# Eight layers in one program: Silu in place of Tanh and a product in the test-time learner, two DMA queues for the rotary loads, norms carried across layers, and a rewritten spiking layer

### Which function is being tuned?

```python
for attn, ffn in blocks:                     # eight sublayers in all
    x = x + _layernorm(attn(_layernorm(x)))
    x = x + _layernorm(ffn(_layernorm(x)))

# L0 ffn: layernorm, causal depthwise conv of 3 taps, then q, k, v
q = q * cos + _rotate_half(q) * sin
k = k * cos + _rotate_half(k) * sin          # attention and experts follow

# L1 ffn: spiking neurons, five steps
y = jnp.square(jax.nn.relu(x @ W_fc.T)) @ W_proj
def step(mem, _):
    reset = spike_fn(mem - 1.0)              # spike_fn(u) = (u > 0)
    mem_new = 0.9 * mem + y - reset * 1.0
    return mem_new, spike_fn(mem_new - 1.0)
out = sum(spikes) / 5

# L3 attn: a small network is trained by 256 steps of gradient descent, one per position
def loss_fn(params, k_t, v_t):
    return jnp.mean((silu(k_t @ W1 + b1) @ W2 + b2 - v_t) ** 2)
params = params - LR * grad(loss_fn)(params, k_t, v_t)
out = silu(q @ W1 + b1) @ W2 + b2
```

### Which lines change?

- Learner: ACT computes Silu straight into the tiles `a` and `A` where it made tanh(h/2) and DVE then formed (tanh + 1) h; tanh is still made once per iteration, for the derivative. The factors 2 and 4 move into the constants. The 16 chunks are written out instead of looped over, and the wait for the updated W2 moves behind the start of the next chunk.
- Rotary stage: the tables are the first transfer of their queue and are awaited later; the parts of k are issued by SP, those of q by ACT; both norms are applied by ACT instead of DVE.
- A layer computes the norm and the transposes of the next layer's first block, into one shared PSUM bank, while it finishes its own last block. This is done by the expert layer and by all later layers but the learner's core.
- Spiking layer: reset and count are one DVE instruction each; the current is read from PSUM, with a decayed copy in a PSUM tile; two buffers hold currents, counts and activations; the tail's norm is applied by ACT; GpSimd counts no spikes.

```diff
+    def carried_dve(self, dve):
+
+        dve.sem_inc(self.norm.var, 1)
+        dve.sem_inc(self.norm.done, 1)
+
+    def carried_pool(self, pool):
+        pool.sem_inc(self.norm.inv, 1)
+
+    def carried_pe(self, pe):
+        pe.sem_inc(self.turned, 1)
...
-        outer, inner = Norm(S, "outer"), Norm(S, "inner")
-        turnP = S.ps("turnP", [P, BL])
+        outer, inner = NormOnAct(S, "outer"), NormOnAct(S, "inner")
+        hn = S.sb("inner_out", [P, TB, P])
+        turnP = M.front_bank
...
+                sp.dma_start(rope[:, :, :], M.rope_in).then_inc(s_rope, 16)
                 for x, (dst, row) in enumerate(((M.KT, 1), (M.QT, 0))):
                     for e in range(2):
                         sp.dma_start(dst[SLOT * e + NTERM:SLOT * e + SLOT, :, :],
                                      M.pads[row:row + 1, :, :].broadcast_to([SLOT - NTERM, HP, T])).then_inc(M.s_pad, 16)
-                sp.dma_start(rope[:, :, :], M.rope_in).then_inc(s_rope, 16)
                 for i in range(NB):
-                    for x, dst, terms in ((1, M.KT, KTERMS), (0, M.QT, QTERMS)):
-                        sp.wait_ge(s_lo, 2 * i + x + 1 if x == 0 else 2 * i + 2)
-                        sp.wait_ge(s_mid, 2 * i + x + 1)
-                        for j, n in enumerate(terms):
-                            for e in range(2):
-                                sp.dma_start(dst[SLOT * e + D * j:SLOT * e + D * j + D, :, cols(i)],
-                                             part[SLOT * e:SLOT * e + SLOT, i % 2, x, n, :]).then_inc(M.s_ld[i], 16)
+                    sp.wait_ge(s_mid, 2 * i + 2)
+                    sp.wait_ge(s_lo, 2 * i + 2)
+                    for j, n in enumerate(KTERMS):
+                        for e in range(2):
+                            sp.dma_start(M.KT[SLOT * e + D * j:SLOT * e + D * j + D, :, cols(i)],
+                                         part[SLOT * e:SLOT * e + SLOT, i % 2, 1, n, :]).then_inc(M.s_ld[i], 16)
...
+                outer_apply(0)
+                inner_apply(0)
                 begin(0)
                 for i in range(NB):
+                    more = i + 1 < NB
+                    if more:
+                        outer_apply(i + 1)
                     if i >= 2:
                         act.wait_ge(M.s_ld[i - 2], N_LD)
...
+                    high(i, 0)
+                    act.wait_ge(s_vP, i + 1)
+                    act.wait_ge(s_zero, 1 if i < 2 else 2)
+                    act.copy(M.Vg[:, i * TB:(i + 1) * TB, :, 0:D],
+                             vP[:, :, :].rearrange("p t (h d) -> p t h d", h=H)).then_inc(s_v, 1)
+                    high(i, 1)
+                    if more:
+                        inner_apply(i + 1)
+                    middle(i, 0)
+                    middle(i, 1)
+                    if more:
                         begin(i + 1)
+                    act.wait_ge(s_mid, 2 * i + 1)
+                    act.wait_ge(s_lo, 2 * i + 1)
+                    for j, n in enumerate(QTERMS):
+                        for e in range(2):
+                            act.dma_start(M.QT[SLOT * e + D * j:SLOT * e + D * j + D, :, cols(i)],
+                                          part[SLOT * e:SLOT * e + SLOT, i % 2, 0, n, :]).then_inc(M.s_ld[i], 16)
...
                 outer.stats(dve, M, own, x_tile(0))
-                outer_apply(0)
-                inner.stats(dve, M, own, u_tile(0))
-                inner_apply(0)
-                dve.wait_ge(s_rope, 16)
+                inner_stats(0)
                 for i in range(NB):
                     more = i + 1 < NB
                     conv(i)
                     if more:
                         outer.stats(dve, M, own, x_tile(i + 1))
+                    if i == 0:
+                        dve.wait_ge(s_rope, 16)
                     rotate(i, 0)
                     rotate(i, 1)
+                    if more:
+                        inner_stats(i + 1)
                     split(i, 0)
-                    if more:
-                        outer_apply(i + 1)
+                    split(i, 1)
                     low(i, 0)
-                    split(i, 1)
-                    if more:
-                        inner.stats(dve, M, own, u_tile(i + 1))
                     low(i, 1)
-                    if more:
-                        inner_apply(i + 1)
...
+        coming = Front(S, M.front_bank, hT=M.front_bank)
...
+                            if e == 2 and c == 2 and not more:
+                                coming.stats(dve, M, own, 0)
+                            if e == 3 and c == 0 and not more:
+                                coming.apply(dve, M, own, 0)
...
+                front.carried_pe(pe)
+                hidden(0)
+                for i in range(NB):
+                    front.pe(pe, M, i + 1)
+                    if i + 1 < NB:
                         hidden(i + 1)
+                    down(i)
...
-                def neurons(own, i):
+                        dve.tensor_tensor(a[:, i % 2, c, :], r[:, c, :], hP[c][:, :], ALU.mult).then_inc(s_a, 1)
+
+                def neurons(i):
                     dve.wait_ge(s_cur, i + 1)
-                    c = cnt[:, :, :].rearrange("p j f -> p (j f)")
-                    m0, m1 = mem[:, 0, :], mem[:, 1, :]
-                    own(dve.tensor_scalar(c, cur[:, :], 1.0, None, ALU.is_gt))
-                    own(dve.scalar_tensor_tensor(m1, cur[:, :], 0.9, cur[:, :], ALU.mult, ALU.add))
-                    own.wait()
-                    dve.sem_inc(s_spk, 1)
+                    y0 = current[:, i % 2, :]
+                    y = yP[i % 2][:, :, :].rearrange("p j f -> p (j f)")
+                    c = cnt[:, i % 2, :, :].rearrange("p j f -> p (j f)")
+                    own(dve.scalar_tensor_tensor(leakP[:, :], y, 0.9, y0, ALU.mult, ALU.add))
+                    own(dve.tensor_scalar(c, y, 1.0, None, ALU.is_gt))
+                    own.wait()
                     for n in range(1, STEPS):
-                        former = c if n == 1 else spk[:, (n - 1) % 2, :]
-                        if n > 1:
-                            own(dve.scalar_tensor_tensor(m1, m0, 0.9, cur[:, :], ALU.mult, ALU.add))
-                            own.wait()
-                        own(dve.tensor_tensor(m0, m1, former, ALU.subtract))
+                        former = y0 if n == 1 else mem[:, (n - 1) % 2, :]
+                        m = mem[:, n % 2, :]
+                        own(dve.scalar_tensor_tensor(m, former, 1.0, leakP[:, :], ALU.is_gt, ALU.subtract, reverse1=True))
                         own.wait()
-                        if n == STEPS - 1:
-                            dve.sem_inc(s_used, 1)
-                        if n > 2:
-                            dve.wait_ge(s_cnt, i * (STEPS - 2) + n - 2)
-                        own(dve.tensor_scalar(spk[:, n % 2, :], m0, 1.0, None, ALU.is_gt))
+                        if n + 1 < STEPS:
+                            own(dve.scalar_tensor_tensor(leakP[:, :], m, 0.9, y, ALU.mult, ALU.add))
+                        own(dve.scalar_tensor_tensor(c, m, 1.0, c, ALU.is_gt, ALU.add))
                         own.wait()
-                        if n < STEPS - 1:
-                            dve.sem_inc(s_spk, 1)
-                    dve.wait_ge(s_cnt, i * (STEPS - 2) + STEPS - 2)
-                    own(dve.tensor_tensor(c, c, spk[:, (STEPS - 1) % 2, :], ALU.add))
-                    own.wait()
-                    dve.sem_inc(tail.y, 1)
-
...
+                    dve.sem_inc(s_used, 1)
+
+                front.carried_dve(dve)
+                front.stats(dve, M, own, 1)
+                front.apply(dve, M, own, 1)
+                for i in range(NB + 1):
+                    if i < NB:
+                        squares(i)
+                    if i > 0:
+                        neurons(i - 1)
+                        tail.stats(dve, M, own, lambda j: cnt[:, (i - 1) % 2, j, :])
+                    if i + 2 <= NB:
                         front.stats(dve, M, own, i + 2)
                         front.apply(dve, M, own, i + 2, after=i + 2)
...
+                    if i > 0:
+                        x = M.X[:, (i - 1) * TB:i * TB, :]
+                        dve.wait_ge(tail.done, i)
+                        own(dve.tensor_tensor(x, x, added[:, :, :], ALU.add))
...
+        def chunks(eng, NI, body):
+
+            if NI == QUICK:
+                for c in range(NCH):
+                    body(c)
...
                 if s.first:
                     act.wait_ge(s_hb, c0 + c + 1)
-                    act.activation(tT[:, :], hb[:, :], ACT.Tanh, scale=0.5).then_inc(s_tT, 1)
+                    act.wait_ge(s_diff, c0 + c + 1)
+                    act.activation(s.ae[:, 0, :], hb[:, :], ACT.Silu).then_inc(s_aT, 1)
                 else:
                     act.wait_ge(s_hT, s.q + 1)
-                    act.activation(tT[:, :], b_(hTP), ACT.Tanh, scale=0.5).then_inc(s_tT, 1)
```

(112 more changed lines are left out.)

240 lines of the change are left out of this document (110 added, 130 removed).

### Where does the old version spend its time?

How to read it: one execution, slowest core, us unless ns; L and a number is a source line. 1 busy time by engine, 2 the same in 40 slices (tenths; PEclk the granted TensorE clock), 3 DMA queues, 4 the chain that set the end, 5 groups by cost and what they waited for, 6 DMA issues and landing times. The chain is left out here.

```text
span 1901.0 us, 26102 instructions
## 1 busy us (share of the span) xinstructions
PE 1300.9 (68%) x8946; PEld 750.1 (39%) x8946; DVE 1165.5 (61%) x2770; ACT 589.9 (31%) x1295; POOL 338.4 (18%) x390
## 2 busy tenths in 40 slices
PE   1332242789989976799969753577644888888757
PEld 0111121223333322466633332244433677777625
DVE  6888374899999910254433278668565666666544
ACT  1111010468877886122212120011112222222122
POOL 4555110000000000000001022233211222322311
PEclk9955565889999999699989877698857888888869
DMA  3000544000000001000000000000000000000000
GB/s 122 0 1 0 89 55 78 2 2 2 3 2 2 2 2 38 31 1 0 1 1 0 1 1 0 1 1 0 1 0 0 1 0 0 0 0 0 0 1 22
DMA packets 12714, 21.80 MB, mean 11 GB/s; under 512 B 1105, under 2 KB 11666, under 8 KB 12050
## 3 DMA queue, kind: packets, MB, share of 16 engines
q1 hardware_dynamic: 12626, 20.67, 5.0%
HBM read 13.12 MB, written 1.05 MB: 7 GB/s over the span
## 5 line engine op out<-in xcount | busy, mean ns | idle before, releaser
L1198 DVE TENSOR_REDUCE l1b_max_parts<-l1b_ringA 128x2 f32<-128x1024 f32 (+4 forms) x288 | 315.7, 1158 | 22.6 <-PE l1b_ringA L1036 14.8
L1148 ACT ACTIVATE l1b_probs<-l1b_ringB 128x512 f32<-128x512 f32 x384 | 208.4, 595 | 54.5 <-PE l1b_ringB L1065 50.0
L1127 PE MATMUL l1b_oP<-l1b_probs,l_v_ones 128*32 128x256 f32 (+2 forms) x2176 | 165.4, 394 | 6.7 <-ACT l1b_probs L1158 1.4
L161 PE MATMUL l_front_bank<-weights,l_front_out 128*128 128x128 f32 x96 | 21.5, 365 | 139.1 <-DVEq L183 81.8
L470 POOL TENSOR_TENSOR l_prod<-l_pr,l_qkv 128x2048 f32<-128x2048 f32 x16 | 86.2, 5388 | 71.2 <-ACT l_pr L425 71.2
L1465 DVE TENSOR_TENSOR l1d_act<-l1d_silu,l1d_vP 128x512 f32<-128x512 f32 x64 | 43.7, 687 | 76.2 <-ACT l1d_silu L1395 74.8
L1065 PE MATMUL l1b_ringB<-l_qT,l_kT 64*128 64x512 bf16 x384 | 77.0, 397 | 19.0 <-ACT l1b_probs L1148 15.1
L1036 PE MATMUL l1b_ringA<-l_kT,l_qT 64*128 64x512 bf16 x384 | 76.8, 409 | 12.2 <-DVE l1b_max_parts L1198 10.4
L1127 PEld LDWEIGHTS l1b_oP<-l1b_probs,l_v_ones 128*32 128x32 f32 x2176 | 48.3, 109 | 72.1 <-ACT l1b_probs L1148 39.0
L2611 ACT COPY l6b_E<-l6b_etP 128x128 f32<-128x128 f32 x80 | 21.2, 265 | 172.0 <-PE l6b_etP L2573 172.0
L1395 ACT ACTIVATE l1d_silu<-l1d_gP 128x512 f32<-128x512 f32 x64 | 38.2, 597 | 114.1 <-PE l1d_vP L1366 114.1
(11 more groups left out here) (414 smaller groups left out, 3008.4 us busy)
## 6 DMA issues: line engine op xcount, KB each, us to landing
l_kT<-l_parts SPq DMA_DIRECT2D x48, 64.0 KB
l_qT<-l_parts SPq DMA_DIRECT2D x48, 64.0 KB
weights<-in_w_dram SPq DMA_DIRECT2D x1, 2759.0 KB, 11.9
l1a_rope<-in_rope_dram SPq DMA_DIRECT2D x1, 2048.0 KB
l_expert_weights<-in_experts_w_dram SPq DMA_DIRECT2D x1, 2048.0 KB, 7.6
l_kT<-in_pads_dram SPq DMA_DIRECT2D x2, 512.0 KB, 9.4
l_qT<-in_pads_dram SPq DMA_DIRECT2D x2, 512.0 KB, 17.6
l_expert_weights<-in_experts_w_dram SPq DMA_DIRECT2D x1, 1024.0 KB, 9.6
```

Of the source, the lines that this page charges most:

```text
L1127: last = pe.matmul(oP[32 * j:32 * j + 32, a:b], M.Vg[:, kt, g * GH + j, :], PT[:, kt % TB, j, a:b], start=kt == 0, stop=kt == TB * qc + TB ...
L1148: last = act.activation(PT[:, k % TB, 2 * p + e, :], src[:, :], ACT.Exp, scale=scale)
L1198: dve.tensor_reduce(dst, src, AX.X, ALU.max).then_inc(s_max, 1)
```

### How fast was the old version?

| what | value |
|---|---|
| time, median of 3 runs (lowest to highest) | 1903.46 us (1898.97 to 1904.16) |
| profiled execution, its time and its span | 1902.73 us, 1901.0 us |
| busy: PE, PEld, DVE, ACT, POOL | 1300.9, 750.1, 1165.5, 589.9, 338.4 us |
| rotary stage, about 203 to 323 us | DVE busy 61.23, PE 31.19, ACT 16.04 us |
| spiking layer, about 1092 to 1195 us | DVE busy 81.17 us in the window 1092 to 1200 |
| learner, about 1474 to 1806 us | PE busy 270.83, DVE 200.66, ACT 69.62 us |

### What did the forecast say?

The prediction took each changed stage to be bounded by a chain of small instructions or transfers, not a full engine. Savings of 42 (learner), 22 (rotary), 23 (carried norms) and 16 us (spiking) sum to 103 us: 1800 us, range 1768 to 1835.

### What happened to the run time?

The kernel now needs 5.6% less time.

The kernel takes 1795.58 us (median of 4 runs, 1791.06 to 1799.57) where it took 1901.22 us beside it: a ratio of 0.9444, 95% interval 0.9412 to 0.9475. The profiled execution has a span of 1791.4 us.

What follows compares the result with a forecast made beforehand.

Steps and rivals of the forecast that it cites:

- the learner: Learner, 16 chunks: Silu, the loop's turn and the later W2 wait save 2.6 us a chunk, about 42 us.
- the spiking layer: Spiking layer: no GpSimd counting, one instruction less per step and its own carried norm save an estimated 16 us.
- the rotary stage: Rotary stage: tables loaded first, two queues for the last transfers and a shorter norm chain save 22 us.
- the carried norms: Layer starts: first norm and turn, 5.05 us in one layer, are spared; five layers give 23 us after added work.
- Silu removes a VectorE product from the chain of each iteration: Learner: the product after tanh and its hand-over leave the chain ahead of TensorE, 4 x 0.3 + 0.9 us a chunk.
- all 80 iterations at 3.16 us: Learner: the forecast's starting point, 80 iterations of about 3.16 us each.
- the moved wait and the loop together: Learner: the loop's turn and the later W2 wait give perhaps 0.5 us more a chunk.
- could add some: TensorE: its clock, lower after idle stretches, could add to the gain; no size given.
- loading the tables first: Rotary stage: the first convolution waits for the tables until 231.95 us, its tile is ready at 219.45; about 10 us.
- the shorter norm chain: Rotary stage: a shorter norm chain in three blocks gives some 4 us.
- The second queue: Rotary stage's end: SP issues k's, then q's last transfers, 7.83 us for the latter; two queues save that.
- The rival: Learner: 160 ScalarE table switches of 1283 ns between Silu and Tanh add 205 us, about 2000 us; slower given 0.02.

### Why the time was right, and why half of its reasons were not

**The total.** 1800 us was forecast, 103 us less; 1795.58 us was measured. The parts missed in both directions: 11 us too little for the learner, 6 too little for the spiking layer, 6 to 7 too much for the rotary stage (with what the attention gave back) and 4 too much for the carried norms. That they cancel in part is luck.

**Main cause: the learner, 53 of 110 us, by a wait that was moved and by TensorE's clock.** The forecast said that Silu removes a VectorE product from the chain of each iteration (34 of its 42 us). That step failed. With Tanh and the product put back, everything else kept, the kernel took 1802.89 us, 7 us more. The forecast also took all 80 iterations at 3.16 us, which makes 15.8 us of a chunk; a chunk took 20.48, and the other 4.7 us, in its first two iterations, had no term. With the learner as it had been, loops, Tanh and products, and only the wait for the updated W2 moved behind the start of the next chunk, it took 1795.95 us: as fast as with the whole change, 0.9443 of the time before (0.9422 to 0.9464). That one line takes a chunk from 20.48 to 17.12 us (in 14 of 15 steps). Of these 3.36 us,

- 0.67 us is the earlier start itself (2.79 to 2.12 us behind the last product of the chunk ahead);
- about 0.66 us is that VectorE's first instructions meet GpSimd's check of the former chunk at another moment: the product goes from 0.82 to 0.29 us and the one ahead of it from 0.66 to 0.54 us;
- about 2.0 us is TensorE's granted clock: in the first two iterations of a chunk it was 0.74 and 0.62 of 2.4 GHz, and it is 1.00 now. A second iteration goes from 4.17 to 3.15 us, the rest of the first from 2.60 to 1.60 us. Before, the clock was full up to 1516.05 us and at half from 1516.46 us on: it fell as TensorE came out of 1.31 us of idle time, and a second idle stretch of 0.85 us followed at the low clock. With the moved wait the two stretches are 0.64 and 0.28 us. The price of the clock shows once by itself: in one of the 15 chunks with the moved wait the clock fell all the same (0.74 over the first iteration), over idle times of 0.64 and 0.26 us, and that chunk's first iteration took 5.73 us instead of 4.73.

The forecast had 0.5 us per chunk for the moved wait and the loop together, and left the clock at "could add some". That is the term that was mis-sized: 0.5 us forecast, 3.36 us measured for the wait alone. That moving the wait keeps the clock up is shown by that run; why it stays up is not, as the length of an idle stretch alone does not decide it (last section).

**Why Silu adds almost nothing on top.** It does shorten the chain: middle iterations go from 3.16 to 2.84 us. But the last iteration grows from 2.92 to 3.14 us and the chunk's start from 4.73 to 4.95 us with the clock full and mostly 5.41 us where it falls, which it does in seven of 15 chunks. VectorE's instructions now fall into the time in which GpSimd checks the chunk. In the timeline of the kernel after, at a chunk's end and the next one's start:

```profile
1502.17 0.72 POOL L2693 TENSOR_TENSOR l6b_diff_before<-l6b_ae_before,l6b_ae 128x256 f32<-128x256 f32 x1 [10.94 <-DVE l6b_ae_last L2660]
1502.26 0.79 DVE L2664 SCALAR_TENSOR_TENSOR l6b_z<-l6b_A,l6b_w 128x128 f32<-128x128 f32 x1
...
1507.05 0.72 POOL L2703 TENSOR_TENSOR l6b_sizes<-l6b_sizes,l6b_square 128x256 f32<-128x256 f32 x1
1507.16 0.76 DVE L2662 SCALAR_TENSOR_TENSOR l6b_w<-l6b_A,l6b_tt 128x128 f32<-128x128 f32 x1
```

Each takes 0.28 to 0.29 us where GpSimd is quiet. What three iterations save, 0.96 us, is mostly given back: over 15 steps a chunk takes 17.00 us on average where the moved wait alone has 17.19. The edits also replace each other: with Silu and written-out chunks but the wait at its old place the kernel took 1798.4 us. So the moved wait is sufficient, not necessary; that a learner without any of the edits, beside the other layers' changes, would be as slow as before was not tried, and rests on the profile before. Writing the chunks out gave nothing that shows beside the moved wait: with loops the kernel took 1792.06 us. Silu alone and written-out chunks alone were not tried.

**Spiking layer, mechanism right as far as it was tried, 16 us forecast, 21.8 measured.** The forecast put the gain down to VectorE instructions that GpSimd's counting had stretched. Twelve additions on GpSimd, put back beside the new instructions in a tile that nothing reads, cost the layer 7.7 us: the counts, with both operands in SBUF, grew from 0.68 to 1.20 us, 6.2 us in all, while the decay step, with one operand in PSUM, stayed at 0.69 us beside the same additions. In the kernel before it was the decay and the subtraction that were stretched: 8 of 12 decay steps took 1.80 us and 4 of 12 subtractions 1.63, the others 0.69. The forecast read the 1430 ns of the decay as that of the overlapped ones; it is the mean of all twelve. With the subtraction's mean of 1005 ns, 12 x (0.74 + 0.31) = 12.6 us were lost to GpSimd, of which the forecast had named only the decay's part. The spared first norm (1092.61 to 1097.66 us before) is worth another 5 us; how the rest splits was not measured, and the kernel before without GpSimd's counting was not run. The Trainium skill says in "SBUF — State Buffer", Who interferes with whom, that a VectorE instruction with two SBUF inputs contends with a GpSimd instruction that reads SBUF, and one with at most one SBUF input, outside the two-port performance modes, does not. By that rule the PSUM operand is what protects the decay step; the trace agrees, 0.69 us beside 1.20 us.

**Rotary stage, 22 us forecast, and 22.4 us earlier, but 7.5 us given back in the attention.** Of the three terms, loading the tables first gave 13.6 us (first convolution at 218.34 instead of 231.95 us; 10 forecast) and the shorter norm chain 9.5 us (three block periods of 51.1 us in all instead of 60.6; 4 forecast). The second queue, for which 8 us were forecast, gave nothing: with all transfers on SyncE's queue again the kernel took 1794.64 us. That step failed because the transfers themselves, and not their issuing, set the pace: from the first to the last they took 81.9 us with two queues, 79.2 us with one and 77.2 us before, with the DMA engines at a busy share of 0.57 each time. Where two queues issue at once, the twelve issues of one take 8.5 to 12.5 us. The attention then starts sooner and waits for the transfers: with one queue it started 6.3 us later and took 6.2 us less to the last of its 16 maximum steps. The two sizes are rough, as the same code with two queues started the attention at 301.1 to 308.0 us from one profiled kernel to the next. The Trainium skill says in "DMA: Bandwidth & Descriptors", Issuing engines are not separate DMA queues, that transfers run on the same 16 DMA engines whichever engine issued them. The trace agrees: 78 GB/s with two queues and 80 GB/s with one.

**Carried norms, 23 us forecast, 19 measured.** The spared first norm is there: keys and values, the surprise layer, the long convolution, the channel mixing and the last layer each lose 3.4 to 5.4 us. The long convolution was forecast at 7.4 us and gave 4.7. The answer stage pays 3.8 us and the experts 0.7 us: their last block now makes the next layer's norm, in the answer stage on VectorE ahead of its own tail. The forecast had 5 us for such work in all layers.

**The rival.** The way to a slower kernel that the forecast named, a change of ScalarE's table at each switch between Silu and Tanh for 205 us, did not happen: four table loads in all, as before. The reading of later Tanh and Silu instructions without a load between was right.

### What carries over to other kernels?

In a chain that runs through TensorE, look first at where its granted clock falls and at the wait just ahead of it: one moved wait, 0.67 us by itself, was worth five times that here, and edits that act on the same gap do not add up. Ahead of taking instructions off VectorE or moving them, see where GpSimd works at that moment and which VectorE instructions have two SBUF operands; an operand in PSUM took the decay step out of that conflict. Where a stage ends earlier, look at the start of the next one for transfers that are still under way before counting the gain.

### What was not expected of the hardware?

TensorE's clock fell at every chunk's start of the kernel before, as TensorE came out of 1.31 us of idle time. How long a single idle stretch lasts does not decide it alone. With the wait moved alone the clock stayed full in 14 of 15 chunks and fell in one, over idle times of 0.64 us each time. With Silu and written-out chunks and the wait at its old place it stayed full over 1.21 us in one chunk, and fell in six others over 0.81 and 0.85 us. After the whole change it falls in seven chunks (a start of 5.41 us, clock 0.70) and not in eight others (a start of 4.95 us, clock 1.00) of the same execution. What decides it stays open.

A second hardware DMA queue did not shorten a series of small SBUF transfers: 81.9 us with two queues and 79.2 us with one. The last twelve issues of one queue took 12.49 us with both at work, where the one queue before took 7.83 us.
